# An attention and feed-forward kernel in split float32: the order of ScalarE and VectorE work around three waits of TensorE

**Trace summary.** The page is one execution under the profiler, slowest core; times in us unless marked ns, Lnnn a source line. Parts: engine busy times, 40 slices in busy tenths (PEclk is TensorE's granted clock), DMA queues, the critical chain, the costliest instruction groups (busy, mean ns, idle before and its releaser), DMA issues.

```text
span 2418.6 us, 41439 instructions
## 1 busy us (share of the span) xinstructions
PE 2366.3 (98%) x16350; PEld 2004.2 (83%) x16350; DVE 1444.0 (60%) x2047; ACT 1129.0 (47%) x1925; POOL 728.6 (30%) x785
## 2 busy tenths in 40 slices
PE   7999999999999999999999999999999999999998
PEld 5888888888888887788888888888887788888887
DVE  4555565656565557756555656565656655565557
ACT  4645455555555455545455555555553322222224
POOL 5323233323323323323232333233234421111111
PEclk9999999999999999999999999999999999999999
DMA  3211111111111121311111111111114121211122
GB/s 132 88 38 55 46 55 47 47 55 38 55 54 60 47 70 58 116 46 56 38 56 46 56 47 47 55 38 55 61 43 162 57 69 57 57 58 54 53 70 79
DMA packets 98217, 146.39 MB, mean 61 GB/s; under 512 B 6769, under 2 KB 76273, under 8 KB 97137
## 3 DMA queue, kind: packets, MB, share of 16 engines
q1 hardware_dynamic: 90096, 119.93, 15.1%
q0 software_dynamic: 7936, 23.86, 3.4%
HBM read 135.38 MB, written 8.39 MB: 59 GB/s over the span
## 4 chain that ended last, share of the span: by engine, by line
PE 91%; DVE 4%; issue 2%; ACT 2%; DMA 0%; ACTq 0%; SPq 0%; DVEq 0%
PE bank L387 27%; PE bank L389 27%; PE bank L388 27%; PE bank L752 5%; PE bank L738 2%; DVE s_lo L1369 1%; PE bank L869 1%; DVE t L1418 1%; PE bank L988 1%; PE bank L986 1%; DVE t_lo L1351 1%; DVE tg L1396 0%; ACT go_hi L1074 0%; PE bank L842 0%; PE bank L968 0%
## 5 line engine op out<-in xcount | busy, mean ns | idle before, releaser
L387 PE MATMUL bank<-t_hi,s_hi 128*128 128x512 f32 x1330 | 536.2, 403 | 3.9 <-DVE tg L1396 2.0
L388 PE MATMUL bank<-t_lo,s_hi 128*128 128x512 f32 x1330 | 520.0, 391 | 0.0
L389 PE MATMUL bank<-t_hi,s_lo 128*128 128x512 f32 x1330 | 519.6, 391 | 0.0
L1369 DVE TENSOR_TENSOR s_lo<-raw,s_hi 128x512 fp32r<-128x512 f32 x381 | 331.9, 887 | 77.1 <-ACT s_hi L1024 76.9
L534 POOL TENSOR_TENSOR sq_acc<-sq_acc,sq 128x512 f32<-128x512 f32 x124 | 162.5, 1311 | 587.5 <-ACT sq L1062 587.5
L1042 ACT ACTIVATE snap<-bank 128x512 f32<-128x512 f32 x381 | 227.3, 597 | 211.0 <-PE bank L389 208.9
L1438 DVE TENSOR_TENSOR acc<-acc,bank 128x512 f32<-128x512 f32 x240 | 164.9, 687 | 229.8 <-PE bank L389 229.6
L387 PEld LDWEIGHTS bank<-t_hi,s_hi 128*128 128x128 f32 x1330 | 250.3, 188 | 55.5 <-issue 3.6
L389 PEld LDWEIGHTS bank<-t_hi,s_lo 128*128 128x128 f32 x1330 | 249.8, 188 | 53.5
L388 PEld LDWEIGHTS bank<-t_lo,s_hi 128*128 128x128 f32 x1330 | 250.4, 188 | 46.7 <-issue 0.2
L518 POOL TENSOR_TENSOR raw<-raw 128x256 f32<-128x256 f32 x127 | 98.7, 777 | 618.3 <-DMA raw<-set_w_dram 618.2
(11 more groups left out here) (155 smaller groups left out, 4391.5 us busy)
## 6 DMA issues: line engine op xcount, KB each, us to landing
raw<-set_w_dram SPq DMA_DIRECT2D x127, 512.0 KB, 3.8
raw_o<-out_w_dram SPq DMA_DIRECT2D x32, 512.0 KB, 4.5
fraw<-ffn_w_dram SPq DMA_DIRECT2D x33, 256.0 KB, 2.7
mb<-misc_dram SPq DMA_DIRECT2D x32, 129.0 KB, 4.1
acc<-x_tok_dram SPq DMA_DIRECT2D x4, 1024.0 KB, 6.1
xst<-x_t_dram SPq DMA_DIRECT2D x4, 1024.0 KB, 11.5
out_dram<-res SPq DMA_DIRECT2D x16, 256.0 KB, 2.0
h_spill_dram<-hst SPq DMA_DIRECT2D x4, 512.0 KB, 4.0
```

Of the source, the lines that this page charges most:

```text
L387: pe.matmul(dst, w_h, x_h, start=first, stop=False, skip_group_check=open_bank)
L388: pe.matmul(dst, w_h, x_l, start=False, stop=False, skip_group_check=open_bank)
L389: return pe.matmul(dst, w_l, x_h, start=False, stop=last, skip_group_check=open_bank)
L1369: dve.tensor_tensor(s_lo[:, w % 2, GROUPS[g], :], raw[:, w % 2, GROUPS[g], :], s_hi[:, w % 2, GROUPS[g], :].bitcast(F32), ALU.subtract).th ...
```

**Starting point.**

| What | Value |
|---|---|
| time, median of 3 runs | 2420.74 us (2420.06 to 2422.2) |
| the profiled execution's own time | 2420.48 us |
| its span | 2418.6 us |
| TensorE (PE) busy | 2366.3 us, 98% |
| VectorE (DVE) busy | 1444.0 us, 60% |
| ScalarE (ACT) busy | 1129.0 us, 47% |
| GpSimd (POOL) busy | 728.6 us, 30% |
| granted TensorE clock, mean | 0.996 |

**Reference program.**

```python
h = einsum('bct,bcd->bdt', x, cond_weights[itok_B_0_15])      # mixing of 32 tokens of a sample
qkv = silu(h @ qkv_w.T)                                       # 512 -> 3 * 4096
...
attn = block-wise linear attention with decay, blocks of 32 tokens
xf = attn * rsqrt(mean(attn * attn) + EPS)
x = x + (sigmoid(h @ gate_w.T) * norm_w * xf) @ out_w.T
gate, up = x @ W_gate.T + lora, x @ W_up.T + lora             # feed-forward
y = (silu(gate) * up) @ W_down.T + lora
x = x + y @ (alpha * sign(weight_real)).T + bias
```

**Modification.** Four things are done.

- In every set, ScalarE and VectorE take the slot `"_"` of the split weights ahead of `square` and `gate_value` of the head before. A head before and weights in that slot come together only in V0 sets.
- At the start, VectorE evicts mixing banks 4 to 7 (counted by the new semaphore `mix_late`), and ScalarE only banks 0 to 3. Of set 1, ScalarE copies the three partial sums (`snap_copy(1, i)`) within `first_set`, between the last right sides and the gate forms. VectorE's right sums stand earlier. Input loads wait for the first gathers.
- Between the halves, `add_x(0, ...)`, `scale_o(1, 1)`, `add_x(1, ...)` and one `gate_lo` move later, to the set Q1 of the second half.
- GpSimd's subtraction in `split_x1` is cut into four.

```diff
             load_x(0, 0)
+            sp.wait_ge(ld_gath[0], 16)
             load_x(0, 1)
+            sp.wait_ge(ld_gath[TPC], 16)
             sp.dma_start(raw_first, set_w[0]).then_inc(ld_first, 16)
-            sp.wait_ge(ld_gath[2 * TPC - 1], 16)
+            sp.wait_ge(ld_gath[2 * TPC - 2], 16)
             load_raw(1)
...
@@ GpSimd, split_x1 @@
-                pool.tensor_tensor(hx_lo_at(c), acc_at(c), hx_hi_at(c).bitcast(F32),
-                                   ALU.subtract).then_inc(x1_lo, 1)
+                for k in range(KH):
+                    pool.tensor_tensor(hx_lo_at(c, k), acc_at(c, k), hx_hi_at(c, k).bitcast(F32),
+                                       ALU.subtract).then_inc(x1_lo, 1)
...
@@ TensorE, first_sums @@
-                pe.wait_ge(mix_out, 4 * c + 4)
+                pe.wait_ge(mix_out, KH)
+                if c:
+                    pe.wait_ge(mix_late, KH)
...
@@ ScalarE, first_set @@
-                for t in range(TPC + 1):
+                for t in range(TPC + 2):
                     mixing_more(t)
                 mixed(0)
+                mixing_more(TPC + 2)
+                mixing_more(TPC + 3)
                 mixed(1)
-                mixing_more(TPC + 1)
                 mixed(2)
                 mixed(3)
-                mixing_more(TPC + 2)
-                mixing_more(TPC + 3)
-                mixed(4)
-                mixed(5)
                 right_hi(0, P1)
-                mixed(6)
-                mixed(7)
                 left_hi(1, 0)
...
                 right_hi(0, P3)
+                form_first(1)
+                form_first(2)
+                snap_copy(1, 0)
                 right_hi(0, P4)
-                for i in range(1, 4):
-                    form_first(i)
+                snap_copy(1, 1)
+                form_first(3)
+                snap_copy(1, 2)
@@ ScalarE, one_set @@
+                prepare(n, "_")
                 if before is not None:
                     square(2 * before + 1)
-                prepare(n, "_")
                 if n != SETS:
-                    snap_copy(n, 0)
+                    if n > 1:
+                        snap_copy(n, 0)
...
@@ VectorE, first_set @@
-                right_sum(0, 0)
+                for i in range(KH, 2 * KH):
+                    dve.wait_ge(mix_done, i + 1)
+                    dve.tensor_copy(mixed_at[i // 2][:, i % 2, :], banks[(i + 4) % 8][:, :]).then_inc(mix_late, 1)
+                    if i == KH + 1:
+                        right_sum(0, 0)
...
                 right_sum(0, 1)
+                right_sum(0, 2)
                 right_lo(0, P6)
                 left_lo(2, 1)
                 right_lo(0, P2)
-                right_sum(0, 2)
+                right_sum(0, 3)
                 right_lo(0, P7)
                 left_lo(2, 2)
-                right_sum(0, 3)
                 right_lo(0, P3)
                 right_lo(0, P4)
@@ VectorE, one_set @@
+                prepare(n, "_")
                 if before is not None:
                     gate_value(2 * before + 1)
-                prepare(n, "_")
...
-                if n == SETS + Q1:
-                    scale_o(1, 1)
...
                 if n == SETS + Q1:
-                    add_x(1, 0)
-                    add_x(1, 1)
-                if h is not None:
+                    add_x(0, 0)
+                    add_x(0, 1)
+                elif h is not None:
                     gate_lo(2 * h)
...
                 if n == SETS + Q0:
                     scale_o(0, 0)
                     scale_o(0, 1)
-                    add_x(0, 0)
-                    add_x(0, 1)
+                if n == SETS + Q1:
+                    scale_o(1, 1)
+                    add_x(1, 0)
+                    add_x(1, 1)
+                    gate_lo(2 * h)
```

More of the change, by code:

```diff
@@ L321, in build @@
         ld_first = sem("ld_first")
-        mix_done, mix_out = sem("mix_done"), sem("mix_out")
+        mix_done, mix_out, mix_late = sem("mix_done"), sem("mix_out"), sem("mix_late")
         t_sum, t_hi_done, t_lo_done = sem("t_sum"), sem("t_hi_done"), sem("t_lo_done")
@@ L436, in _ @@
             load_raw(5)
-            sp.wait_ge(mix_out, 4 * KH)
+            sp.wait_ge(mix_out, 3 * KH)
             for b in range(4):
@@ L581, in split_x1 @@
                     pool.wait_ge(at_done, 4)
-                pool.tensor_tensor(hx_lo_at(c), acc_at(c), hx_hi_at(c).bitcast(F32),
-                                   ALU.subtract).then_inc(x1_lo, 1)
+                for k in range(KH):
+                    pool.tensor_tensor(hx_lo_at(c, k), acc_at(c, k), hx_hi_at(c, k).bitcast(F32),
+                                       ALU.subtract).then_inc(x1_lo, 1)
             def clear(c):
-                pool.wait_ge(x1_lo, c + 1)
+                pool.wait_ge(x1_lo, KH * (c + 1))
                 pool.wait_ge(rank_done, GPC * (c + 1))
@@ L762, in project_out @@
                 if g < 2:
-                    pe.wait_ge(mix_out, 4 * KH)
+                    pe.wait_ge(mix_out, 3 * KH)
                 for i in range(2):
@@ L788, in after @@
                     i = 8 + KH * (n - V1) + j
-                    pe.wait_ge(mix_out, max(i - 1, 8))
+                    pe.wait_ge(mix_out, max(i - 1 - KH, KH))
+                    pe.wait_ge(mix_late, KH)
                     mix(i, bank_out[i % 2])
@@ L929, in funit @@
                     if f == 0:
-                        pe.wait_ge(x1_lo, c + 1)
+                        pe.wait_ge(x1_lo, KH * (c + 1))
                         pe.wait_ge(rk_lo_done, c + 1)
@@ L1010, in right_hi @@
                         act.wait_ge(ld_h[int(j != P1)], 32)
+                    elif j == P3:
+                        act.wait_ge(mix_late, KH)
                     else:
-                        act.wait_ge(mix_out, {P1: 2, P2: 4, P3: 8}[j])
+                        act.wait_ge(mix_out, {P1: 2, P2: 4}[j])
                 else:
@@ L1156, in one_set @@
                         right_hi(1, P1)
-                    snap_copy(n, 1)
+                    if n > 1:
+                        snap_copy(n, 1)
                 else:
@@ L1167, in one_set @@
                     out_hi(n // 8 * 2 - 1)
-                snap_copy(n, 2)
+                if n > 1:
+                    snap_copy(n, 2)
                 if n == SETS:
@@ L1362, in right_sum @@
                 else:
-                    dve.wait_ge(mix_out, 6 if i == 0 else 8)
+                    dve.wait_ge(mix_out, 2 if i == 0 else KH)
+                    dve.wait_ge(mix_late, 2 if i == 0 else KH)
                 wait(dve, t_sum, 4 * half + i)
```

**Effect.** The kernel after took 2397.25 us (median of 4 runs, 2395.57 to 2397.66), the kernel before 2420.49 us (median of 4 runs beside it, 2420.06 to 2422.2): 23.2 us less, a ratio of 0.99 with a 95% interval of 0.9889 to 0.9912. The forecast was 2401 us in a range of 2395 to 2409. The profiled execution after has a span of 2395.9 us (2418.6 before). TensorE is busy for 2363.7 us (2366.3 before), so most of the difference is idle time (52.3 us before, 32.2 us after: 20.1 of 22.7 us); the other 2.6 us are busy time. The granted clock rose from 0.996 to 0.998 in the mean.

The account below looks back on a forecast made before the run. The prediction took TensorE to bound the kernel, with only its idle time to win. Gains of 12 us (handovers), 6 us (start) and 2 us (norm) sum to 20 us, giving 2401 us, range 2395 to 2409.

Parts of the forecast that it names:

- only TensorE's idle time can be won: Whole kernel: TensorE is busy for 2366.3 of 2418.6 us and the change adds no matmul, so only idle time can fall.
- The handovers to the value sets: Last product set of eight to V0: the wait for low weights shrinks to 0.1 to 0.2 us, 14 times, 12 us gained.
- The start: First set's P6 starts at 38 to 40 us instead of 44.09, first sums about 2 us earlier; 6 us gained.
- Around the norm of the first half: TensorE's single 2.1 us wait for a VectorE mask: adding x later lets the mask through; 2 us gained.
- GpSimd's smaller subtractions: Subtractions of x1 on GpSimd, made smaller: claimed to gain nothing.
- The way to the other side: Strongest case against a gain: x additions, start and handover all go wrong, about 2426 us; slower given chance 0.01.
- the later adding of x blocks ScalarE in the second half: First Q1 set of the second half: ScalarE is blocked by later x additions; part of the case for about 2426 us.
- the start fails on its delayed loads: Kernel start: the delayed input loads spoil the gain there; part of the case for about 2426 us.
- the handover only changes what it waits for: Handover to V0: its releaser merely changes from the weights to the bank's copy; part of the case for about 2426 us.

**Why the prediction was right, and where it was wrong.**

**The sum.** The forecast was 2401 us, 20 us less than before; measured were 2397.25 us, 23.2 us less. Three terms were forecast, and a fourth part of the change was put at nothing. The forecast also said that only TensorE's idle time can be won. Idle time fell from 52.3 to 32.2 us, but its busy time fell too, from 2366.3 to 2363.7 us, and its granted clock rose from 0.996 to 0.998 in the mean.

**The handovers to the value sets: right in place and size.** A handover is where the last product set of a group of eight gives way to the first set of value weights. TensorE waited 1.0 us there for the low half of the split value weights, 14 times. The forecast said that with the split ahead of the last head's square, a bank copy would end last and 0.1 to 0.2 us would be left, for 12 us in all. The trace after shows 0.21 us at that place, and two times seven handovers gave 5.93 + 5.85 = 11.8 us. With this reordering alone the kernel took 2409.87 us against 2421.03 us, 11.2 us less. This is the main cause of the measured outcome, about half of it.

**Why it works was told only in part, and the size of the step came out by luck.** The forecast counted the operations that the split passes: a square on ScalarE (0.59 us) and a gate operation on VectorE (0.6 us), 1.2 us together. Against TensorE's clock the low weights did end 1.16 us earlier, but not for these two reasons. VectorE's subtraction started 0.57 us earlier (at 146.72, which is 152.99 with the 6.27 us of the earlier start added, instead of at 153.56): that is ScalarE's step, and passing the gate operation brought next to nothing, since the high weights ended only at 153.44 before. The other 0.59 us are the subtraction's own time, 1.28 us before and 0.69 after. Before, it ran beside GpSimd's addition of the square, which the same square on ScalarE releases, and ended 0.55 us behind it. After, it starts 0.53 us ahead of that addition and is nearly through when it begins. By these numbers, an estimate, 0.59 us of each wait of 1.02 us was this stretching. No kernel was run that moves GpSimd's addition alone.

The two steps do not add up either. With only ScalarE's order changed the kernel took 2428.2 us, 7.2 us more than before: the square and the gate value came half a microsecond later, and the subtraction behind them with it. With only VectorE's order changed it took 2423.04 us, 2.0 us more: the subtraction still waited for the high weights and still ran beside the addition, and the later gate value cost TensorE 0.15 us more at each handover. The stretching was readable ahead: the 1.28 us were in the trace of the kernel before.

**The start: right.** The forecast put P6 of the first set of seven products at 38 to 40 us instead of 44.09, and 6 us gained. It starts at 38.14 us, and the distance at the first handover is 6.27 us. The start's changes alone gave 6.7 us (2414.3 us). The forecast named first that the bank copy moves ahead of a right side and a form. That is the smaller share: with the copies back in the old place, P6 started 1.24 us later and the kernel took 2416.14 us, still 4.7 us less than before. The larger share is left for the earlier mixing and the shorter alternation of the two engines, which the forecast named too.

**Around the norm of the first half: right in kind, too large in size.** Forecast were 2 us from a mask that had waited behind the additions of x. The wait fell from 2.1 to 0.2 us, but the distance between the kernels grew by 1.16 us only. Two things stand against the 1.9 us. First, two new waits of 0.53 us for a bank copy and of 0.40 us for a join (VectorE's sum of a bank and a copied partial sum). For the first the trace after has a chain: the additions end at 995.2, the gate value behind them starts at 996.35, ScalarE's split of it at 997.08 after 2.64 us of waiting, and behind that stand the bank copies, the last of which ends at 999.72; TensorE goes on at 999.86. Second, the granted clock. Before, it was 0.86 in the mean from 991.5 to 1003.8 us, around the mask's wait, and each of the six experiments, which all keep that wait, has a like stretch there; the kernel after has none there, but one of 0.83 from 939 to 949 us, behind a join's wait that both kernels have. That one does not need the later additions: two of the experiments that leave them in place show it too (0.83 over 10 us, with both engines' order turned and with VectorE's alone). The later additions were not run alone, so what they are worth without it stays open.

**GpSimd's smaller subtractions: the step that failed.** The forecast said "Smaller subtractions of x1 on GpSimd: nothing." They gave 3.5 us by the trace and 3.2 us alone (2417.68 us against 2420.84 us). The row for it stood in the waits of the kernel before, 2.7 us for `lb_lo`. Behind it was one GpSimd subtraction of 2048 elements (4.56 us); VectorE's subtraction of 512 elements beside it lasted 4.64 us instead of 0.69. With GpSimd's in four pieces it is 1.36 us. In the Trainium skill, "SBUF — State Buffer", section "Who interferes with whom", a VectorE instruction with two SBUF inputs contends with a GpSimd instruction that reads SBUF, and their contention is an exclusive lock, where the order of issue decides which of the two blocks. The traces agree: VectorE's subtraction ended 0.55 us behind GpSimd's end in both cases of the kernel before (154.29 and 154.84, 1889.97 and 1890.52), a little less than the 0.69 us that it takes alone, and the gate value, which has one input in PSUM, took its 0.68 us under GpSimd's addition.

The waits explain 2.68 us of this, less 0.4 us that the next wait grew (1.24 to 1.64 us) and 1.2 us of a wait that is new behind them, 1.1 us in all. The rest, some 2.4 us, is clock: after the two waits TensorE was granted 0.50 from 1892.8 to 1898.1 us before, and 1.00 from 1873.1 to 1878.5 us, the same stretch of the kernel after. With only GpSimd's subtraction cut in four, it was granted 1.00 there too.

**The way to the other side.** The forecast feared that the later adding of x blocks ScalarE in the second half, that the start fails on its delayed loads, and that the handover only changes what it waits for. The first did happen on ScalarE: its split of a gate value waited 3.89 us for the added x. But TensorE did not wait there; it felt at most the two waits of 0.53 and 0.40 us. The first sums started 2.1 us earlier (18.36 instead of 20.46), and the handover did change over to the bank's copy, with 0.21 us left of 1.02.

**What to carry to other kernels.**

When an operation on VectorE takes longer than others of its shape, look at what GpSimd was doing in that time: here one long GpSimd instruction made a short one of VectorE last as long as itself (4.64 us instead of 0.69). Cutting it in pieces brought 3.2 us, and getting ahead of another was a part of the 11.2 us of the handovers. Where two engines hand an operand on in the order of their programs, look at both orders together; turned on one engine alone it cost 7.2 and 2.0 us here, turned on both it brought 11.2. Counting the operations that a step passes is not enough where the step has a second thing to wait for. And go through every wait of the bottleneck engine in the list before calling a part of the change neutral: the 2.7 us were there to be read.

**What the runs showed that was not expected.**

- A wait of TensorE can cost clock on top. After 6.87 us of idle time the granted clock was 0.50 from 44.0 to 48.1 us, and the 256-column matmuls came every 0.21 us instead of every 0.12; after 2.94 us, in the kernel after, it was 0.51 from 38.1 to 41.4 us. That is level 1.2 GHz instead of 2.4.
- The same wait does not always lead to it. The wait of 1.9 to 2.0 us for a join behind the first half's end is in both kernels (951.11 before, 938.91 after). Before, the granted clock stayed at 1.00; after, it was 0.83 over the next 10 us. Of the six experiments, whose traces all have this wait, two show such a fall and four do not. A gain of 1 or 2 us at such a wait can thus come or go with nothing changed in the program at that place.
- Four GpSimd subtractions of 512 elements took 5.91 us in a row where one of 2048 took 4.56. The cutting itself is the smaller part of it: the next four in the kernel after, with no such VectorE subtraction beside them, took 4.95 us. Of that TensorE saw little: VectorE's next subtraction of this kind took 1.30 us, and the wait for it 1.64 us instead of 1.24.
